# First mixture of experts: gates spread over tokens and multiplied into the relu outputs, downs summed in one PSUM bank

**Trace summary.** The page is one execution under the profiler, slowest core; times in us unless marked ns, Lnnn a source line. Parts: engine busy times, 40 slices in busy tenths (PEclk is TensorE's granted clock), DMA queues, the critical chain, the costliest instruction groups (busy, mean ns, idle before and its releaser), DMA issues.

```text
span 137.0 us, 3005 instructions; the slowest of 8 cores (129.8 to 137.0 us)
## 1 busy us (share of the span) xinstructions
PE 123.8 (90%) x1145; PEld 71.6 (52%) x1145; DVE 79.6 (58%) x244; ACT 74.8 (55%) x178; POOL 31.9 (23%) x70
## 2 busy tenths in 40 slices
PE   7997899879999989897988999977899989999993
PEld 2664333222333345643535997431335537999992
DVE  1416859799994343399255847157975133687400
ACT  4466768968988513478711741150635731599600
POOL 8999599920000002270001001100000001000000
PEclk9999999999999999999999988888758888888888
DMA  3798992000000000003499992000000000000000
GB/s 95 174 170 187 276 310 74 0 0 0 7 0 0 5 0 0 0 5 138 131 190 379 298 347 100 1 2 0 0 5 0 5 0 0 0 7 0 0 0 19
DMA packets 7486, 10.02 MB, mean 73 GB/s; under 512 B 680, under 2 KB 4784, under 8 KB 7472
## 3 DMA queue, kind: packets, MB, share of 16 engines
q1 hardware_dynamic: 7056, 9.44, 24.5%
q10 hardware_dynamic: 416, 0.39, 1.0%
HBM read 9.37 MB, written 0.46 MB: 72 GB/s over the span
## 4 chain that ended last, share of the span: by engine, by line
PE 68%; DVE 17%; ACT 10%; issue 3%; DVEq 0%; POOL 0%; ACTq 0%; POOLq 0%
PE PS L1025 12%; PE PS L1187 10%; PE PS L1332 9%; PE PS L1354 7%; PE PS L1165 5%; DVE mst L794 5%; PE PS L1125 4%; DVE mst L796 4%; DVE junk L790 3%; PE PS L1347 3%; ACT prob L586 3%; PE PS L1080 2%; PE PS L1147 2%; PE PS L1116 2%; PE PS L1200 1%
## 5 line engine op out<-in xcount | busy, mean ns | idle before, releaser
L586 ACT ACTIVATE prob<-PS 128x512 f32<-128x512 f32 x56 | 30.3, 595 | 13.6 <-PE PS L1165 13.2
L1025 PE MATMUL PS<-warm 128*128 128x512 bf16 x99 | 30.1, 422 | 1.5 <-POOL warm L450 0.9
L794 DVE TENSOR_REDUCE mst<-PS 128x1 bf16<-128x512 f32 x32 | 20.0, 685 | 2.4 <-PE PS L1125 2.3
L432 POOL TENSOR_TENSOR rs<-mv,minus_half 128x1 f32<-128x1 f32 (+1 forms) x5 | 2.9, 580 | 76.4 <-DVE mv L716 76.4
L1187 PE MATMUL PS<-prob,Vop 128*9 128x128 f32 (+1 forms) x320 | 17.7, 335 | 0.6 <-ACT osb L594 0.2
L1025 PEld LDWEIGHTS PS<-warm 128*128 128x128 bf16 x99 | 10.1, 110 | 11.8 <-issue 5.3
L1165 PE MATMUL PS<-Qop,Kop 64*128 64x128 bf16 (+1 forms) x160 | 11.6, 250 | 2.4 <-DVE Qop L805 1.8
L1125 PE MATMUL PS<-Kop,Qop 64*128 64x512 bf16 (+1 forms) x64 | 11.5, 379 | 1.2 <-ACT Qop L572 0.6
L1332 PE MATMUL PS<-xT,w1s 128*128 128x128 f32 x80 | 12.1, 301 | 0.0
L630 ACT ACTIVATE hid<-PS,w1s 128x128 f32<-128x128 f32 x40 | 10.9, 361 | 1.5 <-PE PS L1332 1.3
L790 DVE CUSTOM_DVE_ANT_0 junk<-PS,mask_qk 128x512 bf16<-128x512 f32 x16 | 10.2, 687 | 2.0 <-PE PS L1125 1.9
(11 more groups left out here) (213 smaller groups left out, 178.9 us busy)
## 6 DMA issues: line engine op xcount, KB each, us to landing
w1s<-in_w SPq DMA_DIRECT2D x1, 2064.0 KB, 11.7
w2s<-in_w SPq DMA_DIRECT2D x1, 2048.0 KB, 18.2
w1s<-in_w SPq DMA_DIRECT2D x1, 1032.0 KB, 10.4
w2s<-in_w SPq DMA_DIRECT2D x1, 1024.0 KB, 12.9
Kop<-kept_k SPq DMA_DIRECT2D x12, 64.0 KB
pack_middle_rows<-in_middle_rows SPq DMA_DIRECT2D x1, 584.0 KB, 9.1
pack_middle<-in_middle SPq DMA_DIRECT2D x1, 448.0 KB, 7.9
kept_k<-kparts SPq DMA_DIRECT2D x1, 384.0 KB, 2.4
```

What stands on the lines that cost most here:

```text
L586: S.activation(prob[:, u % 2, (2 * k + s % 2) * BANK:(2 * k + s % 2 + 1) * BANK], PS[:, score_place(i, s), :], ACT.Exp, scale=a.exp_scale) ...
L794: V.tensor_reduce(mst[:, g, b, column:column + 1], PS[:, bank, :], AX.X, ALU.max).then_inc(a.turn_done, 1)
L1025: mm(PS[:, bank, :], repeated(P), repeated(BANK), start=True, stop=True)
```

**Old kernel.**

| what | us |
|---|---|
| median of 3 runs | 139.04 (138.91 to 139.12) |
| the profiled execution, its own time | 138.77 |
| its span on the slowest core (core 6) | 137.0 |
| cores 0, 1, 4, 5 | 129.9, 130.2, 130.9, 129.8 (mean granted clock 1.000, 1.000, 0.987, 1.000) |
| cores 2, 3, 7 | 135.6, 135.9, 135.6 (0.922, 0.920, 0.921) |
| TensorE busy | 123.8 (90% of the span) |
| VectorE, ScalarE, GpSimd busy | 79.6, 74.8, 31.9 |

**Task.**

```python
def _moe(x, gW, gb, W1, b1, W2, b2):          # 128 tokens per core, d 128, f 256, 8 experts
    gates = jax.nn.softmax(xf @ gW + gb, axis=-1)
    top2_scores, top2_idx = jax.lax.top_k(gates, 2)
    w = (jax.nn.one_hot(top2_idx, NUM_EXPERTS) * top2_scores[..., None]).sum(1)
    h = jax.nn.relu(jnp.einsum('nd,edf->enf', xf, W1) + b1[:, None, :])
    y = jnp.einsum('enf,efd->end', h, W2) + b2[:, None, :]
    return jnp.einsum('ne,end->nd', w, y)
...
x = _ln(src + attn_out, ln1_g, ln1_b)
return _ln(x + _moe(x, ...), ln2_g, ln2_b)
```

**Change tried.** In the first mixture the downs no longer have banks of their own. Eight transposes spread each expert's gate weights over a block of 128 columns in the banks 5 and 6; VectorE multiplies the relu outputs by them, and all downs, with the bias product among them, add up in bank 4, as in the second mixture. VectorE reads the sum once. Five ups are issued first, then five fills into bank 4, then the eight transposes, then ups and downs in turn. `hid` has a place for each of the eight experts here. The turned weights are made at the fourth down instead of the third, and the bias product comes ahead of the eighth down instead of the fifth.

```diff
@@ -20,8 +20,8 @@
 UNITS = H // HU
 E = 8
 BANK = 512
-BIASES = 4
-UPS, HIDDEN, DOWNS = (3, 4), 5, 3
+BIASES = (7, 4)
+UPS, HIDDEN = (5, 4), 5
 
 
 
@@ -47,6 +47,7 @@
 TAIL_FILLS = ((0, 2, 1), (0, 1, 1), (0, 2, 0))
 NORM_FILLS = ((9, 3, 5), (10, 0), (3, 9, 2, 6), (1,))
 RAW = 2
+GATE_FILLS = 5
 QUARTERED_FROM = 0
 
 ISQ = DH ** -0.5
@@ -126,8 +127,6 @@
         self.weight_ready = sem("weight_ready")
         self.wt_ps = sem("wt_ps")
         self.wt_ready = sem("wt_ready")
-        self.b2_ps = sem("b2_ps")
-        self.acc_ready = sem("acc_ready")
 
 
 class Moe:
@@ -243,7 +242,12 @@
         b2s = sb("b2s", [E, 2, D])
         w1s = [sb(f"w1s{m.i}", [P, E, m.ft * P + m.ft]) for m in M]
         w2s = [sb(f"w2s{m.i}", [P, E, m.ft * P]) for m in M]
-        hid = sb("hid", [P, HIDDEN, 4, P])
+        hid = sb("hid", [P, HIDDEN * 4, P])
+
+        def hidden(m, e):
+
+            at = (e if m.ft * E <= HIDDEN * 4 else e % HIDDEN) * m.ft
+            return hid[:, at:at + m.ft, :]
 
 
         x_loaded, mask0_loaded, mask1_loaded = sem("x_loaded"), sem("mask0_loaded"), sem("mask1_loaded")
@@ -614,10 +618,10 @@
             def experts(i):
                 m = M[i]
                 for e in range(E):
-                    if e == BIASES:
+                    if e == BIASES[i]:
                         act.wait_ge(m.gates.wt_ps, m.i + 1)
                         S.copy(wT[:], PS[0:E, 7, P:2 * P]).then_inc(m.gates.wt_ready, 1)
-                    if e >= HIDDEN:
+                    if i and e >= HIDDEN:
                         act.wait_ge(m.down_ps, e - HIDDEN + 1)
                     elif i:
                         act.wait_ge(M[0].down_ps, E)
@@ -627,7 +631,7 @@
                     else:
                         act.wait_ge(m.up_ps, e + 1)
                     for f in range(m.ft):
-                        S.activation(hid[:, e % HIDDEN, f, :], hid[:, e, f, :] if raw else PS[:, e % 4, f * P:(f + 1) * P], m.act,
+                        S.activation(hidden(m, e)[:, f, :], hidden(m, e)[:, f, :] if raw else PS[:, e % 4, f * P:(f + 1) * P], m.act,
                                      bias=w1s[i][:, e, m.ft * P + f:m.ft * P + f + 1]).then_inc(m.hid_ready, 1)
 
 
@@ -876,7 +880,7 @@
             def scaled_up(m, e):
 
                 dve.wait_ge(m.up_ps, e + 1)
-                V.tensor_tensor(hid[:, e, :, :], PS[:, e, :].rearrange("p (f t) -> p f t", t=P),
+                V.tensor_tensor(hidden(m, e), PS[:, e, :].rearrange("p (f t) -> p f t", t=P),
                                 rs_rows[:].unsqueeze(1).to_broadcast([P, m.ft, P]), ALU.mult).then_inc(up_scaled, 1)
 
             def scaled_tokens():
@@ -885,37 +889,24 @@
                 V.tensor_tensor(xT[:, 0:P], xcT[:], rs_rows[:], ALU.mult).then_inc(xn_ready, 1)
                 scaled_up(M[1], 0)
 
-            def masked_experts(m):
+            def masked_experts(m, res):
 
                 for e in range(E):
                     dve.wait_ge(m.chosen_ps, e // 4 + 1)
                     tokens_chosen = PS[:, 5 + e // 4, e % 4 * P:(e % 4 + 1) * P].unsqueeze(1).to_broadcast([P, 2, P])
                     for f in range(0, m.ft, 2):
                         dve.wait_ge(m.hid_ready, e * m.ft + f + 2)
-                        h = hid[:, e % HIDDEN, f:f + 2, :]
+                        h = hidden(m, e)[:, f:f + 2, :]
                         V.tensor_tensor(h, h, tokens_chosen, ALU.mult).then_inc(m.masked, 1)
+                if not m.i:
+                    link(V.tensor_tensor(KEEP[:], KEEP[:], pack["affine1"], ALU.add))
                 dve.wait_ge(m.down_ps, E)
-                V.tensor_tensor(XB[:, 0, :], PS[:, 4, 0:D], X[:, 0, :], ALU.add).then_inc(m.down_done, 1)
+                V.tensor_tensor(XB[:, 0, :], PS[:, 4, 0:D], res, ALU.add).then_inc(m.down_done, 1)
 
             def residual():
 
                 count(V.tensor_tensor(KEEP[:], XN[:, 0, :], pack["affine0"], ALU.mult))
                 count(V.tensor_tensor(X[:, 0, :], X[:, 0, :], pack["affine3"], ALU.add))
-
-            def experts(m, res):
-
-                for e in range(E):
-                    if e == BIASES:
-                        dve.wait_ge(m.gates.b2_ps, m.i + 1)
-                        dve.wait_ge(m.down_done, e)
-                        V.tensor_tensor(XB[:, 0, :], PS[:, 7, 2 * P:2 * P + D], XB[:, 0, :], ALU.add).then_inc(m.gates.acc_ready, 1)
-                        dve.wait_ge(m.gates.acc_ready, m.i + 1)
-                    dve.wait_ge(m.down_ps, e + 1)
-                    if e:
-                        dve.wait_ge(m.down_done, e)
-                    V.scalar_tensor_tensor(XB[:, 0, :], PS[:, 4 + e % DOWNS, 0:D], gw_[:, e:e + 1], XB[:, 0, :] if e else res,
-                                           ALU.mult, ALU.add).then_inc(m.down_done, 1)
-                dve.wait_ge(m.down_done, E)
 
 
             for c, e in enumerate((1e-5, 1e-6)):
@@ -974,9 +965,9 @@
             dve.wait_ge(turn_ps, N[2].turns_before + 1)
             V.tensor_scalar(xT[:, 0:P], PS[:, 6, 0:P], pack["affcol"][:, 0:1], pack["affcol"][:, 1:2], ALU.mult, ALU.add).then_inc(turned, 1)
             gates(M[0], residual)
-            link(V.tensor_tensor(KEEP[:], KEEP[:], pack["affine1"], ALU.add))
-            experts(M[0], KEEP[:])
-
+            masked_experts(M[0], KEEP[:])
+
+            dve.wait_ge(M[0].down_done, 1)
             variance(N[3], XB)
             dve.wait_ge(var_ready, N[3].i + 1)
             link(V.scalar_tensor_tensor(XN[:, 0, :], XB[:, 0, :], mv[:, 0, 0:1], pack["affine2"], ALU.subtract, ALU.mult))
@@ -996,7 +987,7 @@
             dve.wait_ge(rs_ready, N[5].i + 2)
             gates(M[1], scaled_tokens)
             scaled_up(M[1], 1)
-            masked_experts(M[1])
+            masked_experts(M[1], X[:, 0, :])
 
         @block.tensor
         def _(pe):
@@ -1304,18 +1295,18 @@
 
                 pe.wait_ge(m.gates.weight_ready, m.i + 1)
                 for e in range(E):
-                    last = mm(PS[:, 5 + e // 4, e % 4 * P:(e % 4 + 1) * P], chosen[:, e:e + 1].to_broadcast([P, P]), identb[:],
-                              start=True, stop=True)
+                    rows = PS[:, 5 + e // 4, e % 4 * P:(e % 4 + 1) * P]
+                    if m.topk == 1:
+                        last = mm(rows, chosen[:, e:e + 1].to_broadcast([P, P]), identb[:], start=True, stop=True)
+                    else:
+                        last = nc.tensor.transpose(rows, gw_[:, e:e + 1].to_broadcast([P, P]), ident)
                     if e % 4 == 3:
                         last.then_inc(m.chosen_ps, 1)
 
             def weighted_biases(m):
                 pe.wait_ge(m.gates.wt_ready, m.i + 1)
                 pe.wait_ge(b2_loaded, 16)
-                if m.topk == 1:
-                    mm(PS[:, 4, 0:D], wT[:], b2s[:, m.i, :], start=False, stop=False, skip_group_check=True)
-                else:
-                    mm(PS[:, 7, 2 * P:2 * P + D], wT[:], b2s[:, m.i, :], start=True, stop=True).then_inc(m.gates.b2_ps, 1)
+                mm(PS[:, 4, 0:D], wT[:], b2s[:, m.i, :], start=False, stop=False, skip_group_check=True)
 
             def experts(i):
                 m = M[i]
@@ -1339,38 +1330,27 @@
                     pe.wait_ge(rs_ready, N[5].i + 2)
                     mm(PS[:, 6, 0:P], rs[:, 0:1].to_broadcast([P, P]), ident, start=True, stop=True).then_inc(centred_ps, 1)
 
-                def down(e):
-                    if e >= DOWNS:
-                        pe.wait_ge(m.down_done, e - DOWNS + 1)
-                    for f in range(m.ft):
-                        pe.wait_ge(m.hid_ready, e * m.ft + f + 1)
-                        last = mm(PS[:, 4 + e % DOWNS, 0:D], hid[:, e % HIDDEN, f, :], w2s[i][:, e, f * D:(f + 1) * D],
-                                  start=f == 0, stop=f == m.ft - 1)
-                    last.then_inc(m.down_ps, 1)
-
                 def masked_down(e):
                     for f in range(m.ft):
                         pe.wait_ge(m.masked, (e * m.ft + f) // 2 + 1)
-                        last = mm(PS[:, 4, 0:D], hid[:, e % HIDDEN, f, :], w2s[i][:, e, f * D:(f + 1) * D],
+                        last = mm(PS[:, 4, 0:D], hidden(m, e)[:, f, :], w2s[i][:, e, f * D:(f + 1) * D],
                                   start=e == 0 and f == 0, stop=e == E - 1 and f == m.ft - 1, skip_group_check=True)
                     last.then_inc(m.down_ps, 1)
 
                 pe.wait_ge(m.w_loaded, 32)
                 for e in range(UPS[i]):
                     up(e)
-                if m.topk == 1:
-                    tokens_chosen(m)
+                if not i:
+                    keep_warm(GATE_FILLS, 4)
+                tokens_chosen(m)
                 for e in range(E):
                     if e + UPS[i] < E:
                         up(e + UPS[i])
-                    if e == BIASES - UPS[i] + 1:
+                    if e == max(BIASES[i] - UPS[i] + 1, 0):
                         turned_gates(m)
-                    if e == BIASES:
```

(6 more changed lines are left out.)

**After the run.** Run time went down by 3.2%.

The kernel after took 137.55 us as the median of 4 timed executions (134.43 to 140.55); the kernel before took 138.97 beside it (137.82 to 139.12). The ratio is 0.968 (95% interval 0.965 to 0.972), so the kernel is 3.2% faster. The ratio leaves out the executions in which one pair of cores ran at a lower clock, 140.26 and 140.55 among the timed ones; those that count took 134.43 and 134.83. A fifth execution took 140.37 us, also with one such pair. So three of the five were slower than any execution of the kernel before, and the 3.2% are what the change is worth where no pair falls.

What follows compares the result with a forecast made beforehand. The prediction took TensorE to bound the stage; five fills (1.07 us) and eight transposes (about 0.95 us) add 2.0 us to about 139.0, giving 141.0 us, between 139.3 and 141.9.

Steps and rivals of the forecast that it cites:

- fills and transposes add 2.0 us: On TensorE in the first experts' stage: five fills add 1.07 us, eight transposes about 0.95 us, +2.0 us in sum.
- TensorE bounds the stage: First experts' stage, slowest core: TensorE is busy in all 7.50 us from 76.50 to 84.00 and carries the chain of waits.
- VectorE's accumulations were off the path: First experts' stage: VectorE's accumulations are about 1.0 us off the path, so relieving VectorE gives nothing.
- the masks add no wait: First experts' stage: VectorE makes masks faster than the downs take them, so no wait was added.
- when the fall would come: Clock's fall to 0.81 within the stage: at the same moment +0.4 us; after as much dense work, up to 0.8 back.
- strongest opposite case: Fills and transposes break the dense float32 run, all cores keep full clock, about 134.5 us; faster was given 0.15.

**Why the prediction was wrong.**

**The main cause of the gain is TensorE's clock.** In the profiled execution before, four of the eight cores fell to a granted clock of 0.81 about 4 us into the first experts (78 to 79 us) and stayed there to the end. By their mean clocks cores fall in pairs (0 and 1, 2 and 3, and so on): 47 of 60 pairs over 15 executions before, two to four in each, and 3 of 20 after the change. A core that falls ends at about 136 us before and 138 after, one that doesn't at about 130 and 132. The time is that of the slowest core. Before, each execution had a fallen pair and took about 138 or 139 us; after, those without one took 134.43 and 134.83. But three of the five executions after had one fallen pair, and these took 140.26 to 140.55 us, more than before. The change makes the fall rarer and doesn't rule it out: the medians, 137.55 against 138.97 us, are only 1% apart.

**The changed work was priced right.** The prediction had fills and transposes add 2.0 us (1.07 and 0.95; eight transposes at the 0.11 us that it read make 0.88). At equal clock the stage went from 7.96 to 9.93 us, +1.97, with 1.09 for the fills and 0.88 for the eight transposes. That TensorE bounds the stage, that VectorE's accumulations were off the path and that the masks add no wait came out too: the chain after passes from ups to fills, transposes and downs on TensorE, with no piece of another engine in between. A change that only this sum describes would be 1.4% slower.

**The step that failed: the fall of the clock was taken as fixed.** The prediction saw that one core fell inside the changed stage while another kept 1.000 and ended 7.1 us sooner, and asked only when the fall would come (+0.4 or -0.8 us). It never put a term into the sum for a fall that doesn't come. That term is some 5.7 us: the cores that only fell ended at 135.6 to 135.9 us and those at 1.000 at 129.8 to 130.2. (The rest of the 7.1 us is another loss: the core compared was at 0.50 from 99 to 101 us.) Against 2 us of added work it decides the outcome, and it began where the change acts. The prediction's strongest opposite case, fills and transposes that break the float32 run and leave all cores at full clock at about 134.5 us, is the measured one (134.43 and 134.83 us), but got a chance of 0.15. The forecast of 141.0 us is roughly what the kernel takes when one pair does fall: 140.26 to 140.55 us.

**What carries it.** The five fills put into the old kernel, nothing else changed, gave 133.23 us against 138.42, with none of 20 pairs fallen against 21 of 28. Masks aren't needed: the whole change with all gate weights at 1, so that nothing becomes zero, took 134.02 us. Five ups first without fills left 6 of 24 pairs falling and took 138.15 us in the median; in that kernel TensorE also waits idle for the gates, for 0.29 us. In the whole change several parts overlap: without its fills, with 0.73 us of idle time in their place, none of 16 pairs fell either. Measured against the fills alone, the rest of the change (transposes, masks, one bank) costs: the stage is 9.93 us against 9.05, and the times with no fallen pair are 134.4 to 134.8 us against 133.0 to 133.3 (one 136.5), though the two kernels were not run side by side.

**The data count.** With the hidden values of the old kernel at zero, with the same instructions on TensorE in the same order, no pair of 16 fell and it took 131.84 us at best. So the fall isn't a matter of how busy TensorE is alone: 1.00 us of each us in both. In the old kernel itself core 0 ran the second mixture at full clock and nearly without a gap. Its stretch, with PEclk as the third number from the end:

```profile
core 0: us, PE busy (x) PEld busy (x) DVE busy (x) ACT busy (x) POOL busy (x), PEclk, DMA share, GB/s
...
78.00:79.00 1.00, 1.00 (x11) 1.00 (x10) 0.70 (x2) 0.92 (x4) 0.00 (x0) 1.00 1.05 393
...
115.00:125.00 10.00, 9.97 (x88) 9.38 (x87) 7.54 (x18) 8.69 (x34) 0.00 (x0) 1.00 0.01 2
```

Ten microseconds of float32 products there bring no fall, while four at 74 us did so on four of the eight cores. That stretch differs in more than time: most of its hidden values are masked to zero (one of eight experts counts for a token), and the DMA engines are idle (share 0.01, against 1.05 at 78 us). By the run above zeros can be enough; whether the DMA traffic has a part in the fall was not tested. And at 78 us core 0 does the same work as core 6, 11 matmuls in the microsecond, and doesn't fall.

The Trainium skill, page "TensorE: Matmul & The Clock Gate", section "Seeing it yourself", tells of a peak-current limiter that takes a die to 13/16 of its clock once three of its cores run dense matmuls, and that depends on the data, so that all-zero operands don't trip it. The level agrees (0.81 here), and so does the dependence on data (no fall with hidden values of zero). That the whole die goes doesn't agree with these traces: before, cores 2 and 3 were at 0.92 in the mean and cores 0 and 1 of the same die at 1.000. With the five fills put in, all eight cores ran the same products, and none fell in five executions.

**What stays open.** Why a break of about 1 us so early protects the 6.5 us of dense products behind it, and whether constants are needed in it or idling does as well, wasn't isolated: idle time of 0.73 us came with transposes and masks (0 of 16 pairs fell), idle time of 0.29 us with the new order (6 of 24). A longer break may simply do more, as 0, 0.29 and 1.09 us with 21 of 28, 6 of 24 and 0 of 20 pairs fit, but the three kernels differ in order and in what fills the break. And 0, 1 and 3 fallen pairs of 16 or 20 are too close to rank the kernels that have them. That the limit is on current is what that section of the Trainium skill's page "TensorE: Matmul & The Clock Gate" says; the runs show a dependence on timing and data.

**What to carry to other kernels.**

Look at the granted clock of every core before summing durations: where cores of one execution differ by 6 us in span at 0.92 against 1.00, the moment of the fall is the most expensive event of the program, and a change in that stage must first be judged by whether it can move or prevent it. About 1 us of work that computes nothing, put 1.4 us into the first expert stage, bought 5 us here (133.23 against 138.42 us). Such a gain comes with a chance: count the fallen cores over many executions, as single times of one kernel jump between 134 and 140. And look for the part of a change that carries it: here the fills alone took 133.23 us, and the whole change 134.43 at best.

**What was unexpected of the hardware.**

- The clock falls to 0.81 in pairs of cores, not in whole dies: in the profiled execution before, cores 2, 3 and 6, 7 fell and 0, 1 and 4, 5 did not, and over 15 executions of the kernel two to four pairs fell each time. All four cores fell between 78 and 79 us (each by its own start), and none came back before its end.
- Five fills of constants (1.09 us) took the fallen pairs from 21 of 28 to 0 of 20, and zeros in one operand of the downs took them from 24 of 28 to 0 of 16.
- A different loss comes and goes on single cores: 1.2 GHz (0.50) for some microseconds, from about 18 us on for five cores of the profiled executions, at 25 to 28 and 99 to 101 us for two others. It made a core of the fills-alone kernel 4 us slower (mean clock 0.948, 134.7 us against 130.3 to 130.9 for the cores at 1.0), and that execution took 136.54 us instead of 133.
